# Four edits between the stages of a graph network kernel: table split, nodes' product, end of the softmax, search fetches

### What does this kernel compute?

```python
def L0(feat, efeat, ...):                       # edge softmax per destination
    w_m, w_a = efeat @ W_msg + b_msg, efeat @ W_attn + b_attn   # (E, 16, 16)
    e1, e2 = w_m * feat[src][:, :, None], w_a * feat[src][:, :, None]
    ex = exp(e2 - segment_max(e2, dst)[dst])
    ft = segment_sum(e1 * ex / segment_sum(ex, dst)[dst], dst)
    return ft.sum(axis=1)

def L1(nodes, edge_attr, ...):                  # four rounds, one set of edge weights
    w = kernel_net(edge_attr).reshape(-1, 16, 16)
    for i in range(4):
        agg = segment_sum(einsum('ei,eio->eo', nodes[src], w), dst) * inv_deg
        nodes = gelu(agg + nodes @ root_W[i] + root_b[i])

def L2(x, ...):                                 # two rounds
    agg = segment_sum(x[src], dst); h = relu(((1 + eps) * x + agg) @ wa + ba) @ wb + bb
    ...                                         # log_softmax at the end
def L3(h, efeat, ...):                          # one round, edge weights, batch norm
    ...
x = layernorm(x + L0(x)); x = layernorm(x + L1(x)); x = layernorm(x + L2(x)); x = layernorm(x + L3(x))
```

### Which lines change?

The bf16 parts are split from a copy of the nodes that is already in the parts' order (three transposing f32 copies, then four contiguous passes, in place of one plain copy and four passes that write or read in another order). In p = 1 to 4 the product of the nodes with the root weights and its bias are computed before the stage's last rows have come, not after. In the softmax's end ScalarE makes exp(-ln(den)), and VectorE applies one Newton step in two passes where the reciprocal was. The 25 search fetches are issued one in each of the chunks 20 to 44, not in the last chunks; the masks are stored earlier for it, and the unrolled head of the loop grows from 20 to 48 chunks on GpSimd and from 8 to 16 on SyncE.

```diff
-            pipeline(sp, [(load_idx0, 0), (load_l0, 4), (load_others, 4), (turn_ef, 4)], lead=8)
+            pipeline(sp, [(load_idx0, 0), (load_l0, 4), (load_others, 4), (turn_ef, 4)], lead=16)
...
             def find_near(c, b, r):
-                if not (isinstance(c, int) and c >= C - FIND):
+                if not (isinstance(c, int) and 20 <= c < 20 + HI):
                     return
-                if c == C - FIND:
+                if c == 20:
                     pool.wait_ge(marks_stored, 16 * 2)
                     pool.wait_ge(base_made, 1)
-                k = c - (C - FIND)
-                for h in range(k * HI // FIND, (k + 1) * HI // FIND):
-                    pool.indirect_dma_start(near[:, h, :], None, dst_tile,
-                                            bass.IndirectOffsetOnAxis(ap=tile_of[:, h:h + 1], axis=0)).then_inc(near_loaded[k], 16)
-
-            pipeline(pool, [(gather0, 0), (weigh, 4), (split_ef, 4), (side, 0), (find_near, 5)], lead=20)
+                h = c - 20
+                pool.indirect_dma_start(near[:, h, :], None, dst_tile,
+                                        bass.IndirectOffsetOnAxis(ap=tile_of[:, h:h + 1], axis=0)).then_inc(near_loaded[h * FIND // HI], 16)
+
+            pipeline(pool, [(gather0, 0), (weigh, 4), (split_ef, 4), (side, 0), (find_near, 0)], lead=48)
...
+            for k in range(SPLIT):
+                act.wait_ge(sums_loaded[k], 16 * (HI // SPLIT))
+                if k >= 2:
+                    act.wait_ge(guess_used, k - 1)
+                s.activation(first_guess[k % 2], sq[:, k * HI // SPLIT:(k + 1) * HI // SPLIT, 0:W], ACT.Ln).then_inc(logs_made, 1)
+                act.wait_ge(logs_made, k + 1)
+                s.activation(first_guess[k % 2], first_guess[k % 2], ACT.Exp, scale=-1.0).then_inc(guess_made, 1)
...
+                if p < L2:
+                    dense(W_ROOT + p - 1)
                 pe.wait_ge(lmv_ready, p)
                 te.matmul(ps_agg[:, 0:NF], l_lo[:, :], lmv, start=True, stop=True).then_inc(agg_ready, 1)
-                if p < L2:
-                    dense(W_ROOT + p - 1)
-                elif p == L2:
+                if p == L2:
...
-                den, num = sq[:, at, 0:W], sq[:, at, W:2 * W]
-                done(v.reciprocal(den, den))
+                den, num, guess = sq[:, at, 0:W], sq[:, at, W:2 * W], first_guess[k % 2]
+                done(v.tensor_tensor(den, den, guess, ALU.mult))
+                done(v.scalar_tensor_tensor(den, den, 2.0, guess, ALU.subtract, ALU.mult))
+                dve.sem_inc(guess_used, 1)
                 done(v.tensor_tensor(num, num, den, ALU.mult))
                 done(v.tensor_reduce(N2[:, at, :], num.rearrange("p h (o i) -> p h o i", i=F), X, ALU.add))
-            done(v.tensor_tensor(N1, N2, XN, ALU.add))
+            done(v.tensor_tensor(N1, XN, N2, ALU.subtract))
...
-                done(v.tensor_copy(xs_r, nodes[:, :]))
-                parts = [part.rearrange("p (j f g) -> p j g f", f=F, g=GROUP) for part in xs]
-                split(parts, xs_r[:, 0:NG * GF].rearrange("p (j g f) -> p j g f", f=F, g=GROUP))
+                for j in range(NG):
+                    at = slice(j * GF, (j + 1) * GF)
+                    done(v.tensor_copy(xs_r[:, at].rearrange("p (f g) -> p g f", g=GROUP),
+                                       nodes[:, at].rearrange("p (g f) -> p g f", f=F)), j == NG - 1)
+                split(xs, xs_r[:, 0:NG * GF])
...
+                if p < L2:
+                    dense()
+                    done(v.tensor_tensor(N2, DENSE, over_h(nb[:, B_ROOT + p - 1, :]), ALU.add))
                 dve.wait_ge(last_loaded, 16 * p)
...
                     done(v.tensor_tensor(N1, AGG, over_f(inv_deg[:, :]), ALU.mult))
-                    dense()
-                    done(v.tensor_tensor(N1, N1, DENSE, ALU.add))
-                    done(v.tensor_tensor(N1, N1, over_h(nb[:, B_ROOT + p - 1, :]), ALU.add))
+                    done(v.tensor_tensor(N1, N1, N2, ALU.add))
                     function()
```

More of the change, by code:

```diff
@@ L272, in gnn_resnorm @@
         near_f = within(extra + HI * P, HI * P // FIND).rearrange("p (h e) -> p h e", e=P)
+        first_guess = [within(HI * SW + k * (HI // FIND * W), HI // FIND * W).rearrange("p (h c) -> p h c", c=W) for k in range(2)]
         sq = within(0, HI * SW).rearrange("p (h c) -> p h c", h=HI)
@@ L361, in gnn_resnorm @@
         sums_loaded = sems("sums_loaded", SPLIT)
+        logs_made, guess_made, guess_used = sem("logs_made"), sem("guess_made"), sem("guess_used")
         ef_loaded, ef_made, ef_stored = sem("ef_loaded"), sem("ef_made"), sem("ef_stored")
@@ L438, in load_others @@
                     sp.dma_start(y_d[EP:EP + 1, :], spare[:, W:W + F]).then_inc(zero_rows_stored, 16)
+                if c == 8:
+                    sp.wait_ge(marks_made, 2)
+                    sp.dma_start(keep_d.rearrange("(p t) -> p t", p=P), keep_h).then_inc(marks_stored, 16)
+                    sp.dma_start(key_d.rearrange("(p t) -> p t", p=P), key_h).then_inc(marks_stored, 16)
                 if c == 3:
@@ L459, in _ @@
             sp.wait_ge(zeroed, 1)
-            pipeline(sp, [(load_idx0, 0), (load_l0, 4), (load_others, 4), (turn_ef, 4)], lead=8)
-            sp.wait_ge(marks_made, 2)
-            sp.dma_start(keep_d.rearrange("(p t) -> p t", p=P), keep_h).then_inc(marks_stored, 16)
-            sp.dma_start(key_d.rearrange("(p t) -> p t", p=P), key_h).then_inc(marks_stored, 16)
+            pipeline(sp, [(load_idx0, 0), (load_l0, 4), (load_others, 4), (turn_ef, 4)], lead=16)
             sp.wait_ge(marks_stored, 16 * 2)
@@ L1006, in _ @@
                     dense(W_2B)
-                else:
+                elif p == L3:
                     for k in range(2):
@@ L1209, in _ @@
                 dve.wait_ge(sums_loaded[k], 16 * (HI // SPLIT))
+                dve.wait_ge(guess_made, k + 1)
                 at = slice(k * HI // SPLIT, (k + 1) * HI // SPLIT)
-                den, num = sq[:, at, 0:W], sq[:, at, W:2 * W]
-                done(v.reciprocal(den, den))
+                den, num, guess = sq[:, at, 0:W], sq[:, at, W:2 * W], first_guess[k % 2]
+                done(v.tensor_tensor(den, den, guess, ALU.mult))
+                done(v.scalar_tensor_tensor(den, den, 2.0, guess, ALU.subtract, ALU.mult))
+                dve.sem_inc(guess_used, 1)
                 done(v.tensor_tensor(num, num, den, ALU.mult))
                 done(v.tensor_reduce(N2[:, at, :], num.rearrange("p h (o i) -> p h o i", i=F), X, ALU.add))
-            done(v.tensor_tensor(N1, N2, XN, ALU.add))
+            done(v.tensor_tensor(N1, XN, N2, ALU.subtract))
             layernorm()
```

### Where does the old version spend its time?

The page is one execution under the profiler, slowest core; times in us unless marked ns, Lnnn a source line. Parts: engine busy times, 40 slices in busy tenths (PEclk is TensorE's granted clock), DMA queues, the critical chain, the costliest instruction groups (busy, mean ns, idle before and its releaser), DMA issues. The chain is left out here.

```text
span 7077.6 us, 150141 instructions
## 1 busy us (share of the span) xinstructions
PE 5751.2 (81%) x42317; PEld 4187.2 (59%) x42317; DVE 6159.3 (87%) x7354; ACT 3081.0 (44%) x5027; POOL 4904.9 (69%) x4695
## 2 busy tenths in 40 slices
PE   5676677667775599996999799979996978969996
PEld 3333333333333366665888588858885867857774
DVE  8999999999999777776999699969996867868886
ACT  4566666666665133332444344434441000025553
POOL 8867777777776566665777677767775665657775
PEclk8788888898888799998999899989998989979998
DMA  4444444444445333333545354534542323322221
GB/s 133 124 157 155 152 157 150 158 153 154 155 152 153 90 99 99 99 99 74 118 117 117 80 117 117 117 80 117 116 118 53 70 55 62 69 41 50 50 50 33
DMA packets 828461, 753.77 MB, mean 107 GB/s; under 512 B 309933, under 2 KB 573572, under 8 KB 828129
## 3 DMA queue, kind: packets, MB, share of 16 engines
q1 hardware_dynamic: 451696, 349.02, 19.4%
q10 hardware_dynamic: 239904, 314.25, 12.7%
q0 software_dynamic: 136784, 89.56, 9.4%
HBM read 431.34 MB, written 320.93 MB: 106 GB/s over the span
## 5 line engine op out<-in xcount | busy, mean ns | idle before, releaser
L665 POOL DMA_INDIRECT xg<-node_table,idx x3196 | 3051.1, 955 | 1348.8 <-issue 894.7
L967 PE MATMUL psum<-kw_sb,arena 128*128 128x256 f32 x6528 | 1818.9, 381 | 0.0
L919 PE MATMUL psum<-arena 128*128 128x144 bf16 x22644 | 1548.2, 227 | 141.8 <-DVE arena L1241 105.4
L919 PEld LDWEIGHTS psum<-arena 128*128 128x128 bf16 x22644 | 1465.6, 98 | 248.5 <-DVE arena L1241 90.8
L1284 DVE TENSOR_REDUCE arena<-arena 128x64 f32<-128x1024 f32 x1020 | 1234.1, 1210 | 207.7 <-PE psum L937 207.4
L1275 DVE TENSOR_TENSOR arena<-psum,xg 128x1024 f32<-128x1024 f32 x1020 | 1235.6, 1211 | 94.6 <-PE psum L968 82.2
L967 PEld LDWEIGHTS psum<-kw_sb,arena 128*128 128x128 f32 x6528 | 1002.7, 191 | 387.2 <-issue 98.0
L546 POOL DMA_INDIRECT xg<-in_x_rep,idx x816 | 916.3, 1123 | 243.9 <-issue 202.6
L1112 DVE TENSOR_TENSOR_SCAN arena<-arena 128x512 f32<-128x512 f32 x816 | 1023.6, 1315 | 33.5 <-POOL arena L557 33.4
L854 PE MATMUL psum<-arena,wa_sb 128*128 128x512 f32 x816 | 591.1, 865 | 527.5 <-DVE arena L1088 508.9
L968 PE MATMUL psum<-kb_rows,ones_rows 128*128 128x256 bf16 x3264 | 890.0, 273 | 0.0
(11 more groups left out here) (202 smaller groups left out, 6426.2 us busy)
## 6 DMA issues: line engine op xcount, KB each, us to landing
softmax_sums<-arena ACTq DMA_DIRECT2D x204, 1024.0 KB, 5.8
arena<-edge_hidden SPq DMA_DIRECT2D x612, 256.0 KB
arena<-start_mask SPq DMA_DIRECT2D x204, 256.0 KB, 4.1
edge_hidden<-arena ACTq DMA_DIRECT2D x204, 256.0 KB
xg<-node_table,idx POOLq DMA_INDIRECT x3196
running_sums<-arena ACTq DMA_DIRECT2D x714, 64.0 KB
arena<-src_key SPq DMA_DIRECT2D x408, 96.0 KB
arena<-ef_parts SPq DMA_DIRECT2D x1224, 21.0 KB
```

What stands on the lines that cost most here:

```text
L665: pool.indirect_dma_start(xg3[:, b, k * F:(k + 1) * F], None, tables[p], bass.IndirectOffsetOnAxis(ap=idx3[:, b, k:k + 1], axis=0)).then_i ...
L919: last = te.matmul(ps_g(p, b, k), hot[b][:, (j * m + k) * P:(j * m + k + 1) * P], xs[part][:, j * GF:(j + 1) * GF], start=(j == 0 and part ...
L967: te.matmul(o, hb[q][:, k * P:(k + 1) * P], kw3_sb[:, :], start=True, stop=False)
```

### How long did it take before?

| | us |
|---|---|
| median of 3 runs | 7080.89 (7077.36 to 7082.56) |
| profiled execution | 7079.41 |
| its span in the trace | 7077.6 |
| VectorE busy | 6159.3 (87%) |
| TensorE matmul busy | 5751.2 (81%) |
| GpSimd busy | 4904.9 (69%) |
| ScalarE busy | 3081.0 (44%) |

### Faster or slower?

New time over old: 0.9917, so faster.

| | before | after |
|---|---|---|
| median, us | 7081.66 (4 runs, 7077.36 to 7082.56) | 7021.40 (4 runs, 7018.60 to 7024.74) |
| ratio | | 0.9917, 95% interval 0.9902 to 0.9932 |
| profiled execution, us | 7079.41 | 7019.69 |
| its span, us | 7077.6 | 7017.9 |

What follows compares the result with a forecast made beforehand. It took single chains of waits between stages, not steady rates, as what counts: 16.5 + 18.5 + 18.5 + 4 - 4 = 53.5 us saved, giving 7027 us, 7012 to 7043 in 8 of 10 cases.

Steps and rivals of the forecast that it cites:

- The forecast sum of 53.5 us: Total saving forecast: 16.5 search fetches, 18.5 softmax end, 18.5 nodes' product, 4 split, less 4 for early fetches.
- End of the softmax: First stage's end: five 8.15 us reciprocals hold VectorE; with logarithm and exponential on ScalarE it ends 18.5 us sooner.
- the 5.4 allowed for: Softmax's end, last fifth: estimated ScalarE time after its data, two activations of 1.4 us and two table loads of 1.28.
- Search fetches: First stage's end: VectorE waits for row fetches issued after the last chunks; fetched earlier, sums' first fetch starts 16.5 us sooner.
- Cost of the early fetches: First stage's chunks: 25 fetches among them, where GpSimd has little time left, cost 4 us.
- The prediction's strongest rival: First stage: each of 25 early fetches delays its chunk by 2.5 us, time about 7087 us; slower given 0.02.
- Nodes' product: Ends of four stages: product moves under the 31 us row fetch, removing 4.6 us each, 18.5 us.
- Split: Stage starts: 7.6 us falls to about 3; no gain where ScalarE makes one-hot rows, 4 us in the other three.
- the 1.2 allowed: Split's gain in each of the three stages where ScalarE does not make the one-hot rows; keys land nearly as late.

### Why was the prediction right, and where its mechanism was not?

The change made the kernel 0.83% faster (7081.7 to 7021.4 us; 7027 us was forecast, in a range from 7012 to 7043). The main cause: the chains of waits between the stages got shorter, while the steps inside the stages hardly did. The end of the first stage came 33.75 us earlier and the four ends of p = 1 to 4 lost 4.6 us each, 52.1 of the 59.7 us between the two profiled spans; the steps of all seven later stages lost 7.6. With one part of the change taken back at a time, the stretch it belongs to grew again: 17.7 us with the reciprocals back, 17.2 with the search fetches and the masks' store late, 18.4 in the four ends with the nodes' product late. The forecast sum of 53.5 us was some 6 us short, since it set 4 us against the early fetches, which cost next to nothing, and had 4 us for the split where all steps together gave 7.6; part of that may be variation, as two traces of the changed kernel differ by 4.7 us.

**End of the softmax, forecast 18.5, measured 17.6.** The prediction's step was that five reciprocals of 8.15 us on VectorE, not the fetches, set this end; it holds. With them put back the stretch from the first fetch of sums to the first table was 70.2 us, with logarithm and exponential on ScalarE and a Newton step 52.5. Once VectorE's share of a fifth had fallen from 11.2 us to 6, the fetches (33.2 us from the first to the last) paced the rest. After the last data ScalarE needed 4.0 us, not the 5.4 allowed for: only one of the two table loads lies behind the data, since the other runs while ScalarE waits.

**Search fetches, forecast 16.5, measured 16.1, and for half of it the wrong reason.** The first fetch of the sums came 16.1 us earlier, and the prediction put the whole of it on the place of the search fetches in the last chunks. With the fetches alone put back there the first table came only 8.8 us later. The rest lay in a wait that the prediction did not see: the program has the fetches wait for the store of the two masks, and the old program issued that store at 2241.5 us, after SyncE's last chunk. With the store late as well, the first search fetch moved from 2240.1 to 2248.3, GpSimd's product of the last chunk came behind fetches, VectorE waited 5.76 us for it, and the first table was 17.2 us late. The move of the store, which looked like a mere condition of the change, was worth as much as the move of the fetches. The number fitted all the same because it was worked out from where the chain could start with no fetch in its way, whatever had held the fetches up, and because the change moved the store too. By the kernel's layout it is VectorE's search that writes over the masks, not the fetches, so the wait could have stood in front of the search instead; no run tried that. The row of the kernel before did not give it away: it named VectorE as what ended GpSimd's wait, at an instruction that was not the last thing waited for.

**Cost of the early fetches, allowed 4, measured at most 0.2.** Issued one in each of 25 chunks (280 to 533 us) they took GpSimd time while VectorE set the pace. From 240 to 360 us, with eight of the fetches in it, GpSimd's busy time rose from 93.0 to 102.4 us, and VectorE's stayed at 112.9. From VectorE's scan of the 18th chunk to that of the 55th, the stretch that holds all 25, it took 394.90 to 394.93 us in three traces with the fetches late and 394.94 to 395.07 in five with them early. The prediction's strongest rival, 2.5 us lost for each, had taken its price from the end of the stage, where five fetches stood in a row before one product; a single fetch fitted into GpSimd's slack.

**Nodes' product, forecast 18.5, measured 18.4.** It is a chain of a transpose, a copy, a product and two sums that needs only the old nodes; under the 31 us in which GpSimd fetches the last rows it costs nothing: with it put back behind the rows, each of the four ends was 4.5 to 4.6 us longer again.

**Split, forecast 4, and this is the term that was wrongly reasoned.** The split itself fell from 7.7 us to 3.0. The prediction held that nothing could be gained where ScalarE makes the one-hot rows, since its wait for the keys lasts longer than the split. That is so in p = 2 to 4, but p = 7 is such a stage too, and there VectorE clears four groups of rows (2.6 us) before the split. The timeline of all engines before shows, at the start of p = 7, ScalarE done before the split:

```profile
6309.49 0.39 SPq L473 DMA_DIRECT2D node_table<-nodes  x1
...
6316.85 1.25 ACT L783 ACTIVATE arena<-arena,con 128x1152 bf16<-128x1152 bf16 x1
...
6317.88 2.06 DVE L1168 TENSOR_TENSOR arena<-arena 128x432 bf16<-128x432 f32 x1
...
6320.09 0.58 PE L975 MATMUL psum<-arena,w_sb 63*128 63x512 bf16 x1 [20.42 <-DVEq L1231]
```

(line 1231 signals that the split is done), and after, TensorE waits for other things:

```profile
6257.10 0.61 DVE L1178 TENSOR_TENSOR arena<-arena 128x432 bf16<-128x432 f32 x1
...
6259.35 0.58 PE L985 MATMUL psum<-arena,w_sb 63*128 63x512 bf16 x1 [17.28 <-DMA arena<-ef_parts]
...
6260.82 3.42 PE L929 MATMUL psum<-arena 128*128 128x144 bf16 x27 [0.90 <-ACT arena L793]
```

The first pick product (TensorE's first product with one-hot rows) of p = 7 started 11.12 us after the table before and 8.93 after, and the steps of p = 7 took 712.7 and 713.3 us in two traces with the old split against 709.8 to 711.3 in six with the new one: 2.4 us, which is shown. In p = 1, 5 and 6 the pick product also started 1.7 to 1.9 us sooner, held by DMAs (in p = 5 and 6 that of the keys) from then on, against the 1.2 allowed. Whether that reached the ends of these stages stays open: the steps of p = 1 range over 2.0 us, those of p = 5 over 6.9 and those of p = 6 over 7.2 among traces whose programs for those stages are alike, so of the 7.6 us that all steps together lost in the first pair of traces, about 5 can be neither credited to the split nor denied to it. A total time shows it no better: with the old split alone put back the kernel took 7020.5 us in one series of runs, and the changed kernel 7014.4 in another and 7021.4 in a third.

### What carries over to other kernels?

Between stages, find the one chain and cut each link by what ends last there: a long instruction goes to an idle engine until the data's arrival sets the pace, and work that needs only old data goes under the next fetch. When an operation is moved earlier, look at every wait in front of it, those that guard reused memory as well: here a store that sat at the end of a queue's program was half of the delay. To credit a part of a few us, compare the stretches it can touch in several traces, not two totals.

### What did the runs show of the hardware that was not expected?

ScalarE loaded a function table between logarithm and exponential every time, ten loads of 1.28 us for the five parts: a pair of activations of 1.27 us takes 3.85 us with the load between. The Trainium skill, page "ScalarE: Activation LUTs", section "Table sets: the hidden batching unit", names a set that holds both functions and counts one load for the pair; this case's trace differs, with a load before each of the ten activations, and the measurement decides. It cost little here, since the load before each logarithm lay in the wait for rows.

The order in which VectorE's passes read and write set their time, at the same number of elements: the conversion of 128x432 values from f32 to bf16 took 2.04 us when it stepped through its output and 0.38 with both sides in one run, while the three copies that put the f32 values into that order took 0.92 us together.
